# Causal masks as one 384-column product, nearer router slots for the last two pairs, block lists over partitions

### What does this kernel compute?

```python
# causal attention, 8 heads of 16
mask = triu(ones((s, s)), k=1) * -1e10
wts = softmax(einsum('bhqd,bhkd->bhqk', q, k) / sqrt(hd) + mask, -1)
t = t + einsum('bhqk,bhkd->bhqd', wts, v) @ Wo.T + bo
# mixture of 16 experts, two of them for each token
router_logits = ln(t) @ router_w.T
top_vals, top_idx = top_k(router_logits, 2)
weights = softmax(top_vals)
t = t + sum_e combine[:, e] * ((silu(x @ wg[e]) * (x @ wu[e])) @ wd[e])
```

### What does the change do?

Both mask tiles grow to 384 columns: the triangle in the first and third block of 128, zeros in between. In the causal stage one product of the identity with that tile opens the bank (it overwrites), and the two products of queries and keys add to it. The router's steps of pairs 6 and 7 (of 0 to 7) move 7 and 8 slots nearer, some of them no nearer than a least offset, and a pair's scatters are split in two groups of four, three slots apart. The block lists are made with one block to a partition; two transposes on TensorE then turn the two columns into rows.

```diff
-                select(keep.mask_q[:], [[-1, P]], 0, 1, ALU.is_ge, MASKED)
-                select(keep.mask_k[:], [[1, P]], 0, -1, ALU.is_ge, MASKED).then_inc(step, 1)
+                for mask, sign in ((keep.mask_q, 1), (keep.mask_k, -1)):
+                    diagonals = mask[:].rearrange("p (t n) -> p t n", n=P)[:, 0:3:2, :]
+                    last = select(diagonals, [[0, IMG_TILES], [-sign, P]], 0, sign, ALU.is_ge, MASKED)
+                last.then_inc(step, 1)
                 pool.wait_ge(step, 3)
...
+        def routed(slot, offset, earliest=0):
+
+            early = {PAIRS - 2: 7, PAIRS - 1: 8}
+            return [q for q in range(PAIRS)
+                    if slot == q * SPAN + (max(offset - early[q], earliest) if q in early else offset)]
+
         def clears_up_to(image):
...
                     if router:
-                        for q in due(g, 48):
+                        for q in routed(g, 48, 43):
                             router.invert(pool, q + 1)
-                        for q in due(g, 65):
+                        for q in routed(g, 65):
                             router.mark_rows(pool, q + 1)
-                            for j in range(PAIR_TILES):
+                            for j in range(2):
+                                router.scatter(pool, q + 1, j)
+                        for q in routed(g, 68):
+                            for j in range(2, PAIR_TILES):
                                 router.scatter(pool, q + 1, j)
...
                             router.stats_of(dve, q + 1, (2, 3))
-                        for q in due(g, 46):
+                        for q in routed(g, 46, 42):
                             router.aggregate(dve, q + 1)
-                        for q in due(g, 50):
+                        for q in routed(g, 50, 44):
                             router.shift(dve, q + 1)
-                        for q in due(g, 59):
+                        for q in routed(g, 59):
                             router.choose_top(dve, q + 1, in_bank[0])
-                        for q in due(g, 60):
+                        for q in routed(g, 60):
                             router.choose_index(dve, q + 1)
-                        for q in due(g, 61):
+                        for q in routed(g, 61):
                             router.pick(dve, q + 1)
-                        for q in due(g, 63):
+                        for q in routed(g, 63):
                             router.place_rows(dve, q + 1, in_bank[0])
-                        for q in due(g, 64):
+                        for q in routed(g, 64):
                             router.send_rows(dve, q + 1, in_bank[0])
                 if router:
-                    router.list_blocks(dve)
+                    router.list_blocks(dve, in_bank[0])
...
                     else:
-                        for q in due(g, 53):
+                        for q in routed(g, 53):
                             router.norm_tiles(act, q + 1, (0,))
-                        for q in due(g, 54):
+                        for q in routed(g, 54):
                             router.norm_tiles(act, q + 1, (1, 2))
-                        for q in due(g, 55):
+                        for q in routed(g, 55):
                             router.norm_tiles(act, q + 1, (3,))
                     if router:
-                        for q in due(g, 57):
+                        for q in routed(g, 57):
                             router.channels(act, q + 1, in_bank[0])
-                        for q in due(g, 60):
+                        for q in routed(g, 60):
                             router.keep_rows(act, q + 1)
...
                     bank = score_bank[n % 2]
+                    if causal:
+                        nc.tensor.matmul(bank[:, 0:width], keep.ident_bf[:], keep.mask_q[:], start=True, stop=False)
                     start = 0
...
                                                 split[0][:, buffer, h, tile * P:(tile + 1) * P],
-                                                split[1][:, buffer, h, 0:keys], start=True, stop=not causal)
-                        if causal:
-                            last = nc.tensor.matmul(bank[:, stop - P:stop], keep.ident_bf[:], keep.mask_q[:],
-                                                    start=False, stop=True)
+                                                split[1][:, buffer, h, 0:keys], start=not causal,
+                                                stop=not causal or tile == IMG_TILES - 1)
                         start = stop
...
                     bank = keyed_bank[n % 2]
+                    if causal:
+                        nc.tensor.matmul(bank[:, 0:width], keep.ident_bf[:], keep.mask_k[:], start=True, stop=False)
                     for k in range(IMG_TILES):
...
                         last = nc.tensor.matmul(cols, split[1][:, buffer, h, k * P:(k + 1) * P],
-                                                split[0][:, buffer, h, after:PIXELS], start=True, stop=not causal)
-                        if causal:
-                            last = nc.tensor.matmul(cols[:, 0:P], keep.ident_bf[:], keep.mask_k[:], start=False,
-                                                    stop=True)
+                                                split[0][:, buffer, h, after:PIXELS], start=not causal,
+                                                stop=not causal or k == IMG_TILES - 1)
                     last.then_inc(keyed_ready, 1)
...
                     if router:
-                        for q in due(g, 56):
+                        for q in routed(g, 56):
                             pe.wait_ge(low_ready[1], min(q + 5, PAIRS))
+                            if q > 0:
+                                pe.wait_ge(router.counted, q + 1)
                             router.turn_tokens(pe, q + 1, in_bank[0])
-                        for q in due(g, 58):
+                        for q in routed(g, 58):
                             router.logits_of(pe, q + 1, in_bank[0])
-                        for q in due(g, 62):
+                        for q in routed(g, 62):
                             router.rank(pe, q + 1, in_bank[0])
+                if router:
+                    router.turn_tables(pe, in_bank[0])
...
                         router.send_rows(dve, q + 1, bank_r)
-                router.list_blocks(dve)
+                router.list_blocks(dve, bank_r)
...
                         router.rank(pe, q + 1, bank_r)
+                router.turn_tables(pe, bank_r)
...
         self.need_i = sb("need_i", [P, E], I32)
-        self.block_i, self.block_number = sb("block_i", [1, moe.blocks], I32), sb("block_number", [1, moe.blocks])
-        self.past = sb("past", [1, moe.blocks, E])
-        self.expert_f, self.first_f, self.row_start = (sb(x, [1, moe.blocks]) for x in (
-            "expert_f", "first_f", "row_start"))
+        self.block_i, self.block_number = sb("block_i", [P, 1], I32), sb("block_number", [P, 1])
+        self.past, self.first_f, self.tables = sb("past", [P, E]), sb("first_f", [P, 1]), sb("tables", [P, 2])
+        self.tables_made, self.tables_turned = (routing.sem(f"{n_}_r_{x}") for x in ("tables_made", "tables_turned"))
         self.pads_stored = routing.sems(f"{n_}_r_pads_stored", 2)
...
         iota(self.region_i[:], [[self.moe.region, E]], base=0, channel_multiplier=0).then_inc(self.numbers_ready, 1)
-        iota(self.block_i[:], [[1, self.moe.blocks]], base=0, channel_multiplier=0).then_inc(self.numbers_ready, 1)
+        iota(self.block_i[:], [[0, 1]], base=0, channel_multiplier=1).then_inc(self.numbers_ready, 1)
         iota(self.answer_at[:], [[P, K], [K * P, TILES]], base=0, channel_multiplier=1)\
...
-    def list_blocks(self, dve):
+    def list_blocks(self, dve, bank):
...
-        over = [1, blocks, E]
-        link(nc.vector.tensor_tensor(self.past[:], self.through[0:1, :].unsqueeze(1).to_broadcast(over),
-                                     self.block_number[:].unsqueeze(2).to_broadcast(over), ALU.is_le))
-        link(nc.vector.tensor_reduce(self.expert_f[:], self.past[:], AXIS.X, ALU.add))
-        link(nc.vector.tensor_tensor(self.past[:], self.past[:], self.need[0:1, :].unsqueeze(1).to_broadcast(over),
-                                     ALU.mult))
+        link(nc.vector.tensor_scalar(self.past[:], self.through[:], self.block_number[:, 0:1], None, ALU.is_le))
+        nc.vector.tensor_reduce(self.tables[:, 0:1], self.past[:], AXIS.X, ALU.add)
+        link(nc.vector.tensor_tensor(self.past[:], self.past[:], self.need[:], ALU.mult))
         link(nc.vector.tensor_reduce(self.first_f[:], self.past[:], AXIS.X, ALU.add))
-        link(nc.vector.tensor_tensor(self.row_start[:], self.block_number[:], self.first_f[:], ALU.subtract))
-        link(nc.vector.tensor_scalar(self.row_start[:], self.row_start[:], float(P), None, ALU.mult))
```

(25 more changed lines are left out.)

### What did one profiled run look like?

The page is one execution under the profiler, slowest core; times in us unless marked ns, Lnnn a source line. Parts: engine busy times, 40 slices in busy tenths (PEclk is TensorE's granted clock), DMA queues, the critical chain, the costliest instruction groups (busy, mean ns, idle before and its releaser), DMA issues. The chain is left out here.

```text
span 950.8 us, 19896 instructions
## 1 busy us (share of the span) xinstructions
PE 708.7 (75%) x5731; PEld 592.4 (62%) x5732; DVE 548.2 (58%) x1815; ACT 499.7 (53%) x1087; POOL 404.5 (43%) x527
## 2 busy tenths in 40 slices
PE   0447999998557787269972799999998408999913
PEld 0125677766346676159971688788886308999912
DVE  5947788877237776425533666777665332444426
ACT  2622666676535666147640244555556207888824
POOL 3035444420023565326654111145434634888824
PEclk9857999999968988569995699999999557999965
DMA  4006333432062000112214544445532122333227
GB/s 141 0 14 162 99 92 98 112 102 58 2 178 48 22 24 24 44 51 71 69 34 90 162 129 140 131 143 148 143 109 60 43 67 74 95 91 91 75 79 205
DMA packets 111947, 83.64 MB, mean 88 GB/s; under 512 B 23169, under 2 KB 106241, under 8 KB 111873
## 3 DMA queue, kind: packets, MB, share of 16 engines
q1 hardware_dynamic: 103232, 67.72, 26.8%
q0 software_dynamic: 6912, 14.22, 4.5%
q10 hardware_dynamic: 1728, 0.79, 0.3%
HBM read 28.61 MB, written 19.47 MB: 51 GB/s over the span
## 5 line engine op out<-in xcount | busy, mean ns | idle before, releaser
L867 ACT ACTIVATE a_probs<-a_keyed 128x512 f32<-128x512 f32 (+1 forms) x256 | 137.5, 542 | 127.7 <-PE a_keyed L1047 74.4
L1024 PE MATMUL a_score<-k_split,q_split 128*128 128x256 f32 (+1 forms) x512 | 145.3, 356 | 16.7 <-DMA k_split<-a_k_low 13.7
L2138 POOL DMA_INDIRECT m_y_rows<-m_b_y_now,m_b_answer_at x120 | 117.3, 977 | 59.6 <-issue 46.8
L2218 PE MATMUL m_b_h<-m_b_xT,m_b_w_now 128*128 128x128 f32 x960 | 131.8, 282 | 1.4 <-ACT m_b_w_now L2164 1.4
L1044 PE MATMUL a_keyed<-q_split,k_split 128*128 128x256 f32 (+1 forms) x512 | 122.7, 312 | 1.2 <-DMA q_split<-a_peak_parts 1.2
L2218 PEld LDWEIGHTS m_b_h<-m_b_xT,m_b_w_now 128*128 128x128 f32 x960 | 121.4, 198 | 2.3 <-issue 2.3
L1024 PEld LDWEIGHTS a_score<-k_split,q_split 128*128 128x128 f32 x512 | 92.6, 203 | 47.4 <-issue 36.0
L1797 POOL DMA_INDIRECT m_x_rows<-m_r_rows,m_r_row_to x96 | 95.7, 997 | 40.0 <-issue 23.1
L718 DVE TENSOR_REDUCE a_chunk_peak<-a_score 128x3 f32<-128x384 f32 x128 | 70.8, 554 | 49.3 <-PE a_score L1028 47.2
L718 DVE TENSOR_REDUCE a_peak<-a_score 128x2 f32<-128x512 f32 x128 | 86.2, 685 | 20.8 <-PE a_score L1024 20.4
L1044 PEld LDWEIGHTS a_keyed<-q_split,k_split 128*128 128x128 f32 x512 | 91.7, 198 | 3.8 <-ACT a_probs L867 2.4
(11 more groups left out here) (276 smaller groups left out, 1451.2 us busy)
## 6 DMA issues: line engine op xcount, KB each, us to landing
q_split<-a_q_high SPq DMA_DIRECT2D x64, 128.0 KB, 2.4
k_split<-a_k_high SPq DMA_DIRECT2D x64, 128.0 KB, 2.5
q_split<-a_q_low SPq DMA_DIRECT2D x64, 128.0 KB, 2.5
k_split<-a_k_low SPq DMA_DIRECT2D x64, 128.0 KB, 2.4
m_b_x_now<-m_x_rows SPq DMA_DIRECT2D x120, 64.5 KB
m_found<-m_y_rows SPq DMA_DIRECT2D x8, 512.0 KB
xin<-in_x SPq DMA_DIRECT2D x4, 512.0 KB
m_w_in<-in_L_ffn_W SPq DMA_DIRECT2D x1, 2048.0 KB
```

Source lines behind the costliest of these rows:

```text
L867: nc.scalar.activation(probs[:, n % HEADS, 0:width], keyed_bank[n % 2][:, 0:width], ACT.Exp, scale=DH ** -0.5).then_inc(probs_ready, 1)
L1024: last = nc.tensor.matmul(bank[:, start:stop], split[0][:, buffer, h, tile * P:(tile + 1) * P], split[1][:, buffer, h, 0:keys], start=True ...
L2138: pool.indirect_dma_start(out=y_rows, out_offset=bass.IndirectOffsetOnAxis(ap=answer_at[i][:], axis=0), in_=y_now[i][:], in_offset=None)\
L2218: last = nc.tensor.matmul(bank_h[i % 2][:, cols], w_now[i % STAGED][:, cols], xT[i][:], start=True, stop=True)
```

### How long did it take before?

| what | us |
|---|---|
| median of three runs | 952.64 (951.75 to 954.07) |
| profiled execution, its own time | 952.58 |
| span of its trace | 950.8 |
| TensorE busy in the span | 708.7 (75%) |
| VectorE, ScalarE, GpSimd busy | 548.2, 499.7, 404.5 |
| TensorE busy, tenths in the slices from 523 to 737 us (causal attention) | 7 9 9 9 9 9 9 9 8 |

### What happened to the run time?

Change in run time: -1.2%.

The changed kernel takes 943.44 us (median of five runs, 938.58 to 946.64) against 954.01 us for the kernel before (951.75 to 956.97). The ratio is 0.9884, with a 95% interval of 0.9846 to 0.9922: about 11 us faster, where 7 us slower was forecast. The profiled execution took 943.63 us and the span of its trace is 941.9.

The account below looks back on a forecast made before the run. The prediction took TensorE to bound the kernel where the masks are applied, and GpSimd's scatters to bound the router's tail. It summed 952.6 + 6 (masked products) + 1 (tail) = 960 us, range 949 to 967.

Parts of the forecast that it names:

- The rival that the forecast named: Causal attention: float32 weight load hides behind the 384-column mask, product about 0.40 us; with earlier tail 944 us; faster 0.16.
- the earlier tail: Router's tail, in the forecast's strongest way to the other side: it ends earlier, contributing to a time of 944 us.
- What bounds the stretch: Causal attention, where masks are applied: TensorE bounds the kernel, busy 90% or more of nearly every slice, products without gaps.
- The price of the added columns: Causal scores and keyed scores: 384-column mask makes each product 0.46 to 0.47 us for 0.43; +6 us counted.
- the forecast's own 0.12: Causal attention: a product of 128 columns without a mask would take about 0.12 us.
- The tail: Router's tail, bound by GpSimd's scatters: shorter listing gains nothing directly, last pair's inverse deviation stands between scatter halves; +1 us.

### Why was the forecast wrong?

The forecast said 960 us and slower, because a mask widened from 256 to 384 columns would cost TensorE 0.03 us more in each of 256 products. The kernel became 11 us faster. The step that failed is that price: a score took 0.40 us and a keyed score 0.35 instead of 0.46 to 0.47, because one 384-column mask ahead of both products costs less than two of 128 columns, one behind each product. The rival that the forecast named, a float32 load of weights hiding behind the longer mask (a product of 0.40 us, 944 us in all), is what the runs point to. That its time came out so near the measured 943.44 us is partly luck: the earlier tail that it counted on did not come, and some 2 us came from a higher clock, of which it said nothing (an estimate: 3.2 us in the first 20 heads, of which the products there can explain about one, as most of these slots have no keyed score yet).

1. **What bounds the stretch: right.** TensorE sets the pace of the causal attention. When a score and its keyed score went from 0.87 us to 0.75 to 0.77 in a row, the stretch over 128 heads went from 204.7 to 191.8 us, 0.10 us for each head. Of these 12.9 us, 9.7 lie in the last 108 heads, where the granted clock is 1.00 in both kernels, and 3.2 in the first 20, where the clock before was lower (0.68 from 536 to 552 us, 0.89 in the changed kernel). With masks and products alternating, a mask opening each product, the products cost what they cost before, and yet the time was 0.9972 of before with that clock at 0.99; the median granted clock of its ten executions is 0.864, of the kernel before 0.859. Why the clock differs no run shows.

2. **The price of the added columns: wrong, and the main cause of the measured outcome.** The forecast took the 0.05 us by which a masked 256-column pair outlasts a masked 128-column pair as the price of any 128 columns. It is the price of columns in the float32 product, not in a mask of up to 256 columns ahead of it. With masks and products alternating, but 384 and then 512 columns of mask for a score instead of 256, a score or keyed score still took 0.42 to 0.43 us. With one mask ahead of both products, going from 384 to 512 columns cost the full 0.05 us. So a mask up to 256 columns (about 0.11 us of stream, by 0.053 us for 128) runs beside something at least as long, and one beyond 384 does not. In the trace the load of the next product's float32 weights starts with the mask (both at 642.29 us). The reading that fits is that one long mask pays its stream once and covers a load, while a mask of 128 columns leaves a part of a load standing. Counting 0.24 + 0.05 us for the long mask and its 256-column product, where the forecast had 0.24 + 0.11, gives 0.41 with the forecast's own 0.12 for the 128-column product; the trace shows 0.40 for a score and 0.35 to 0.36 for a keyed score, where the 256-column product goes first.

   The Trainium skill, page "TensorE: Matmul & The Clock Gate", section "Step-by-step: what each phase is for", says that the next tile's weights load while this tile's matmul runs; that 128 more columns of mask left an alternating product at 0.43 us agrees. By the rule of the same page of the Trainium skill, section "LDWEIGHTS (loading the stationary operand)", columns divided by 1.2, a load of 128 columns takes about 107 ns, an estimate. The widths agree with it: a mask of 256 columns is hidden, and the step from 384 to 512 is not. The recorded durations agree only for the bfloat16 loads, 0.10 us; the float32 loads are recorded at 0.19 to 0.21 us each in the causal attention of the kernel before, and at 0.36 us for two in the changed one.

3. **The masks alone carry the gain.** With only the masks changed the kernel took 0.9872 of its time before (946.06 us for 958.83), and with all else changed and the masks as they were, 1.0012 (0.9989 to 1.0034).

4. **How the 0.10 us of a head are made up: settled in part.** With the 384 columns in two masks, both ahead of the products, a head took 0.81 us; alternating, 0.86; as one mask, 0.75 to 0.77. So about half comes from putting the masks side by side, which turns once instead of twice between bfloat16 and float32 in a product, and half from making them one. Over the last 108 heads the split is 3.3 and 5.3 us (177.7 alternating, 174.4 with two masks ahead, 169.0 with one). Two numbers fitted afterwards reproduce these orders and widths: a float32 load of 0.107 us beside the stream ahead of it, and 0.028 us for each turn back to bfloat16. With streams of 0.053 us for 128 columns, the alternating order is 0.107 + 0.053 + 0.028 + 0.107 + 0.107 + 0.028 = 0.43; one mask of 384 is 0.160 + 0.107 + 0.107 + 0.028 = 0.40 for a score and 0.160 + 0.107 + 0.053 + 0.028 = 0.35 for a keyed score. The fit does not reach the unmasked products of the first attention, 0.15 to 0.17 us each where it would give 0.11; there VectorE's peak of a head takes 0.69 us on average, about as long as the head's four products, so their pace may not be TensorE's own. Nor is 0.107 us a recorded duration of a float32 load (0.19 to 0.21), and no run changed the load itself. So that a load of that length stands behind it, and that the turn has a price, is argued from widths and from where the loads start, not shown.

5. **The tail: right in mechanism, its size not told from nothing.** The forecast counted +1 us for nearer slots that put the last pair's inverse deviation between two halves of the scatters, and nothing for the shorter block lists. Without the new masks the rest measured 1.1 us slower, with an interval that spans 1 us faster to 3 us slower, so that 1.1 lies so near the +1 proves little. The inverse deviation starts 21.1 us after the last keyed score instead of 15.7, the row counts that the stores of padding rows wait for come 32.2 us after it instead of 29.3, and the first expert rows are loaded 56.3 us after it instead of 52.5. The block tables were ready some 14 us ahead of that load before, and 18 in the changed kernel. Whether the stores of padding rows or the scatters end last there was not tried.

### What carries over to other kernels?

Don't price a short product by its columns when float32 weights load right behind it: widen it in the same order and see whether the time moves, since its stream may be hidden, as 128 more columns were here. Small bfloat16 products that open a PSUM group are worth gathering into one long product ahead of the float32 ones: here that took a head from 0.86 to 0.75 us, though all the added columns are zeros. When a kernel gains without its products getting shorter, compare the granted clock of the stretch before looking for another cause. A step moved to an earlier slot on one engine can push a later step of the same chain back, so the slot is judged by the last pair's end, not by its own start.

### What was not expected of the hardware?

In the record a float32 product starts 0.03 to 0.04 us after the mask ahead of it, whether that mask has 128, 256, 384 or 512 columns (641.89 and 641.92 for 384, where the stream alone takes 0.16). Start times of neighbouring products thus say nothing on their price; only the period from one mask to the same mask of the next head does. And two masks of the same total width cost less side by side than between the products: 0.81 us for a head instead of 0.86.
